# Three of the four combination steps in two rounded parts of y, the late clears on ScalarE, the output copy behind all w2 loads

## The edit

Three parts. (1) In steps 0, 1 and 2, y is split: ScalarE writes `y_hi`, y rounded to F32R, and VectorE writes `y_lo`, the rest, also F32R. `to_out` is now F32R, and `combine` does two F32R matmuls (hi, lo) for each half of the slots; step 3 keeps its fp32 matmul. ScalarE's copy for step d stands behind its gelu of step d+1. (2) `w1_got` of steps 2 and 3 is cleared by ScalarE, ahead of its switch to gelu, and no longer by GpSimd. (3) SyncE's queue loads the w2 of experts 0 to 5 ahead of the wait for the gathers, then experts 6 and 7, and last the copy of x to the output.

```diff
+        y_hi = sb("y_hi", [PAIRS, 2, H], F32R)
+        y_lo = sb("y_lo", [PAIRS, 2, H], F32R)
-        to_out = sb("to_out", [PAIRS, D, SLOTS])
+        to_out = sb("to_out", [PAIRS, D, SLOTS], F32R)
...
@@ SyncE
             for e in range(E):
-                if e == E // 2:
+                if e == E - 2:
                     for d in range(D):
                         sp.wait_ge(w1_in[d], 16)
                 sp.dma_start(w2_sb[:, e, :, :], w2[e].rearrange("(f p) c -> p f c", p=P)).then_inc(w2_in[e], 16)
-                if e == E // 2 - 1:
-                    for g in range(XG):
-                        sp.wait_ge(x_in[g], 16)
-                    sp.dma_start(out_tiles, x_sb[:, :, :]).then_inc(copied, 16)
+            for g in range(XG):
+                sp.wait_ge(x_in[g], 16)
+            sp.dma_start(out_tiles, x_sb[:, :, :]).then_inc(copied, 16)
...
@@ GpSimd
-            for d in range(2, D):
-                g.memset(w1_got[:, d, :], 0.0).then_inc(far_clear, 1)
...
             def gather(d):
-                if d < 2:
-                    pool.wait_ge(cleared, 2)
-                else:
-                    pool.wait_ge(far_clear, 2)
+                pool.wait_ge(cleared, d + 1)
                 pool.wait_ge(indexed, d + 1)
...
@@ TensorE
             def combine(d):
                 pe.wait_ge(paired, d + 1)
-                pe.wait_ge(y_set, d + 1)
-                for t in range(ST):
-                    nc.tensor.matmul(OUT[t], to_out[:, d, t * P:(t + 1) * P], y[:, d % 2, :],
-                                     start=(d == 0), stop=(d == D - 1)).then_inc(combined, 1)
+                if d == D - 1:
+                    pe.wait_ge(y_set, d + 1)
+                    for t in range(ST):
+                        nc.tensor.matmul(OUT[t], to_out[:, d, t * P:(t + 1) * P].bitcast(F32), y[:, d % 2, :],
+                                         start=False, stop=True).then_inc(combined, 1)
+                else:
+                    pe.wait_ge(y_hi_set, d + 1)
+                    pe.wait_ge(y_lo_set, d + 1)
+                    for t in range(ST):
+                        nc.tensor.matmul(OUT[t], to_out[:, d, t * P:(t + 1) * P], y_hi[:, d % 2, :], start=(d == 0), stop=False)
+                        nc.tensor.matmul(OUT[t], to_out[:, d, t * P:(t + 1) * P], y_lo[:, d % 2, :],
+                                         start=False, stop=False).then_inc(combined, 1)
...
@@ ScalarE
             for t in range(ST):
                 nc.scalar.activation(base[:, t, :], first_two[:, :], ACT.Identity, scale=inactive[:, t:t + 1],
                                      bias=unused[:, t:t + 1]).then_inc(base_set, 1)
+            clear_got(2)
+            clear_got(3)
             act.wait_ge(warmed, 1)
...
+            def round_y(d):
+                act.wait_ge(y_set, d + 1)
+                if d >= 2:
+                    act.wait_ge(combined, ST * (d - 1))
+                nc.scalar.copy(y_hi[:, d % 2, :], y[:, d % 2, :]).then_inc(y_hi_set, 1)
+
             for d in range(D):
                 gelu(d)
+                if d >= 1:
+                    round_y(d - 1)
...
@@ VectorE
+            def rest_y(d):
+                dve.wait_ge(y_hi_set, d + 1)
+                v.tensor_tensor(y_lo[:, d % 2, :], y[:, d % 2, :], y_hi[:, d % 2, :], ALU.subtract).then_inc(y_lo_set, 1)
...
             take_y(0)
             for d in range(D):
                 v.tensor_scalar(to_out[:, d, :], slot1[:, :], pairs[:, d, 3:4], None, ALU.is_equal).then_inc(paired, 1)
+            rest_y(0)
...
             take_y(1)
+            rest_y(1)
             link(v.tensor_scalar(fine[:, :], faults[:, :], 0.0, None, ALU.is_le))
             v.tensor_reduce(fine_sum[:, :], fine[:, :], AX_X, ALU.add).then_inc(summed_up, 1)
             take_y(2)
+            rest_y(2)
             take_y(3)
```

More of the change, by code:

```diff
@@ L246, in adaln_ffn_kernel @@
         far_in = sem("far_in")
-        far_clear = sem("far_clear")
         inactive_set = sem("inactive_set")
@@ L281, in adaln_ffn_kernel @@
         y_set = sem("y_set")
+        y_hi_set = sem("y_hi_set")
+        y_lo_set = sem("y_lo_set")
         added = sem("added")
```

## The program it belongs to

```python
# x: (32, 64, 256) f32, cond: (32, 256) f32, router_w: (8, 256), w1: (8, 256, 1024), w2: (8, 1024, 256)
c = cond[:, None, :] + cumsum(relu(x) * 0.001, axis=1)
fl = floor(c)
spikes = (fl - concatenate([floor(cond)[:, None, :], fl[:, :-1, :]], axis=1)) / 0.001   # mostly zero
x_flat = spikes.reshape(2048, 256)
probs = softmax(x_flat @ router_w.T)                      # 8 experts
top_v, top_i = top_k(probs, 2);  top_v /= sum(top_v)
for k in range(2):                                        # expert capacity C = 640
    # tokens are put into their expert's buffer in order, those beyond C are dropped
    h = gelu(einsum('ech,ehf->ecf', expert_in, w1))       # exact gelu
    y = einsum('ecf,efh->ech', h, w2)
    out += y[token's slot] * gate[:, None]
return x + out.reshape(32, 64, 256)
```

## Where the time went without the edit

| | |
|---|---|
| time, median of 3 (lowest to highest) | 72.16 us (72.02 to 72.26) |
| profiled execution, its own time | 71.76 us |
| its span in the trace | 70.0 us |
| PE busy | 54.5 us (78%) |
| DVE / ACT / POOL busy | 37.6 / 22.9 / 19.5 us |
| DMA moved | 14.82 MB |

### Its profile

How to read it: one execution, slowest core, us unless ns; L and a number is a source line. 1 busy time by engine, 2 the same in 40 slices (tenths; PEclk the granted TensorE clock), 3 DMA queues, 4 the chain that set the end, 5 groups by cost and what they waited for, 6 DMA issues and landing times.

```text
span 70.0 us, 1283 instructions
## 1 busy us (share of the span) xinstructions
PE 54.5 (78%) x435; PEld 33.6 (48%) x435; DVE 37.6 (54%) x167; ACT 22.9 (33%) x55; POOL 19.5 (28%) x55
## 2 busy tenths in 40 slices
PE   3947992799949982259969999999999999995000
PEld 1303340444516581135429668976696654662000
DVE  0493399788599849998789925960310020025000
ACT  0699144067581027997002300660024000000000
POOL 5899679000000700004766820000000000000730
PEclk9999999999999999555699999999999999999996
DMA  0599999999999993000177960799999930000130
GB/s 0 166 360 294 363 348 349 349 334 347 349 347 376 388 381 117 0 0 0 31 192 255 321 232 14 176 382 315 368 354 342 350 123 0 0 0 0 30 101 9
DMA packets 13545, 14.82 MB, mean 212 GB/s; under 512 B 652, under 2 KB 13046, under 8 KB 13536
## 3 DMA queue, kind: packets, MB, share of 16 engines
q1 hardware_dynamic: 12608, 12.62, 55.6%
q0 software_dynamic: 816, 2.01, 9.2%
q10 hardware_dynamic: 112, 0.07, 0.4%
HBM read 13.08 MB, written 2.36 MB: 220 GB/s over the span
## 4 chain that ended last, share of the span: by engine, by line
PE 27%; DMA 26%; DVE 14%; issue 10%; ACT 6%; POOL 6%; SPq 4%; ACTq 2%; POOLq 0%; DVEq 0%
DMA w_sb<-in_L_ffn_w_dram 18%; DMA w_got<-in_L_ffn_w_dram,w_index 8%; PE bank L495 8%; PE bank L546 6%; PE bank L654 5%; DVE rate L837 4%; SPq L346 4%; POOL out_dram L470 3%; ACT w_got L737 3%; POOL w_got L451 3%; PE bank L663 2%; PE bank L501 2%; ACT L737 2%; PE bank L512 2%; ACTq L733 1%
## 5 line engine op out<-in xcount | busy, mean ns | idle before, releaser
L654 PE MATMUL bank<-w_sb,spare_sb 128*64 128x256 f32 x128 | 15.3, 383 | 0.1
L654 PEld LDWEIGHTS bank<-w_sb,spare_sb 128*64 128x64 f32 x128 | 9.0, 137 | 5.3 <-DMA w_sb<-in_L_ffn_w_dram 0.6
L767 ACT ACTIVATE spare_sb<-bank 128x512 f32<-128x512 f32 x8 | 4.8, 597 | 16.0 <-PE bank L638 16.0
L495 PE MATMUL bank<-rate,cum_seq 128*128 128x512 f32 x16 | 8.5, 611 | 1.8 <-DVE rate L837 1.7
L482 PE MATMUL bank<-ones_b 128*128 128x512 bf16 x23 | 8.8, 522 | 1.1 <-POOL ones_b L374 1.1
L978 DVE TENSOR_SCALAR rate<-bank,pair_gate 128x256 f32<-128x256 f32 x4 | 1.9, 484 | 14.0 <-PE bank L654 14.0
L470 POOL DMA_INDIRECT out_dram<-floors,out_index x2 | 2.0, 1010 | 24.6 <-DVE floors L1056 24.3
L754 ACT ACTIVATE spikes<-bank 128x256 bf16<-128x256 f32 x16 | 6.0, 379 | 7.3 <-PE bank L512 7.1
L638 PE MATMUL bank<-ev_pair,w_got 128*128 128x128 f32 x64 | 7.8, 278 | 0.6 <-DMA w_got<-in_L_ffn_w_dram,w_index 0.6
L638 PEld LDWEIGHTS bank<-ev_pair,w_got 128*128 128x128 f32 x64 | 7.5, 192 | 1.2 <-DMA w_got<-in_L_ffn_w_dram,w_index 1.1
L876 DVE TENSOR_SCALAR floors<-bank 128x512 bf16<-128x512 f32 x8 | 5.5, 689 | 3.4 <-PE bank L501 3.1
(11 more groups left out here) (171 smaller groups left out, 74.4 us busy)
## 6 DMA issues: line engine op xcount, KB each, us to landing
w_sb<-in_L_ffn_w_dram SPq DMA_DIRECT2D x8, 1024.0 KB, 11.0
x_sb<-in_x_dram SPq DMA_DIRECT2D x8, 256.0 KB, 4.8
out_dram<-x_sb SPq DMA_DIRECT2D x1, 2048.0 KB, 14.3
cond<-in_cond_dram ACTq DMA_DIRECT2D x2, 32.0 KB, 2.2
w_got<-in_L_ffn_w_dram,w_index POOLq DMA_INDIRECT x4, 5.8
cond<-in_cond_dram SPq DMA_DIRECT2D x1, 32.0 KB, 2.0
x_rows<-in_x_dram,out_index POOLq DMA_INDIRECT x2, 3.7
out_dram<-floors,out_index POOLq DMA_INDIRECT x2, 3.0
```

Source lines behind the costliest of these rows:

```text
L495: nc.tensor.matmul(CUM[g % 4][:, 0:GW], cum_seq[:, :], rate[:, g % RING, :, :].rearrange("p j c -> p (j c)"), start=True, stop=False)
L654: mm = nc.tensor.matmul(Y[d % 2][at, :], hT[:, d % 2, f, at], w2_sb[:, 2 * d + side, f, :], start=(f == 0), stop=(f == FC - 1))
L767: nc.scalar.activation(hT[:, d % 2, half * CH:(half + 1) * CH, :].rearrange("p f n -> p (f n)"), HID[d % 2][half][:, 0:CH * PAIRS], ACT.Ge ...
```

## Forecast, written ahead of the run

From about 37 to 64 us TensorE's own work was taken as the bound. Savings of 0.8 + 0.5 + 0.5 + 0.25 = 2.05 us were to bring 72.16 us to about 70.2 us, range 69.6 to 71.4 us.

## Measured

The edit saved 3.6% of the run time.

The kernel after takes 69.53 us (69.52 to 69.75), the kernel before beside it 72.21 us (72.02 to 73.17). The ratio is 0.9644, with a 95% interval of 0.9613 to 0.9675, so the change gains 2.6 us. The forecast was 70.2 us. The profiled execution after took 69.52 us, with a span of 67.7 us.

What follows compares the result with a forecast made beforehand.

Steps and rivals of the forecast that it cites:

- The last project loses its wait for w2, 0.8 us: In TensorE's last project (4.45 us against 3.67 us), loading two more w2 ahead of the gathers removes the gap: about 0.8 us.
- The first two combinations save 0.5 us each: Combinations of steps 0 and 1: four F32R matmuls in 0.52 us replace about 1.0 us of fp32, saving about 0.5 us each.
- The third saves 0.25 us, as the last y must still be made: Step 2's combination covers 0.48 us of VectorE making the last y; TensorE then waits a little, so 0.25 us is counted.
- The gains add up: Over the whole kernel, the savings of the w2 load and the three combinations sum to 2.05 us.
- The clears cost nothing: The two clears go where ScalarE has 5.21 us idle ahead of its first gelu, and should cost nothing.
- The copy of x lands near 58.3 us and is not waited for: Last in SyncE's queue, the copy lands near 58.3 us; active rows are written from about 62 us, leaving nearly 4 us.
- The forecast's way to a slower kernel: The copy, now last, lands only at about 65 us and the final writes wait: 73.1 us; chance of slower 0.06.

## Afterwards

### Why the prediction was right in direction and about a fifth short in size

The forecast was a gain of 2.05 us, to 70.2 us (72.16 us less 2.05 us is 70.11 us, so its sum and its time are 0.1 us apart); measured were 2.6 us, to 69.53 us, just below the lower end of the forecast's range, 69.6 us. By the traces 0.78 us came from the w2 load and 0.92 us from the three shorter combinations. The rest, 0.9 us, came from what the forecast had put at zero: the two clears that left GpSimd. The combinations had been put 0.33 us too high, which hides part of that miss, so that the total came this near is in part luck.

In the kernel before, GpSimd's two memsets ran from 10.43 to 12.28 us, and a VectorE operation that takes 0.42 us otherwise lasted 2.67 us beside them, with TensorE waiting 1.70 us for it. All five traces with the memsets in that place had one rate operation (VectorE's `rate` out of x) of 2.20 to 2.67 us, and the four traces without them there had none over 0.43 us. With the clears put back into the new kernel the ratio to before went from 0.9576 (0.9472 to 0.968) to 0.9758 (0.9683 to 0.9833) on the same chip, which is 1.3 us; by the medians it is 0.85 us (69.38 and 70.23 us). With them on GpSimd but run 2.4 us earlier, when VectorE had no operation from SBUF to SBUF, the ratio was 0.9613 (0.9535 to 0.969). So it is where in time they stand and not the engine.

The Trainium skill, page "SBUF — State Buffer", section "Who interferes with whom", says that VectorE and GpSimd share one pair of ports, that whoever issues first has it for its whole instruction while the other waits, and that a tensor_scalar can be one of the VectorE operations that use it. The traces agree as to who is held up and until when (the operation ends at 12.5 us, the memsets at 12.2 to 12.3 us); they do not show the ports, and as the operation's record starts ahead of the memset's they do not show who was first.

Point by point:

- *The last project loses its wait for w2, 0.8 us.* Right: 4.38 us became 3.60 us, start to start, which is 0.78 us. With the new order of loads alone the last project ran without a gap, and from the first hidden step to the verdict matmul, the small matmul behind the last combination, were 26.23 us instead of 27.00 us.
- *The first two combinations save 0.5 us each.* A little too much: 0.40 and 0.38 us. The forecast took eight bf16 matmuls in 1.05 us as the pace, 0.52 us for four. The F32R ones run at 0.11 to 0.12 us each once they run, but the first takes 0.22 us until the second starts, and a combination comes to 0.57 and 0.68 us.
- *The third saves 0.25 us, as the last y must still be made.* Right in kind, too large: 0.14 us. The last fp32 combination starts 0.75 us behind the start of the third, when VectorE has the last y ready (60.02 + 0.48 us).
- *The gains add up.* Right for the loads and the combinations together, and only together: with the two parts of y alone the same stretch took 27.13 us, no less than before, as the last project then needed 5.44 us for 3.60 us of work, waiting for w2. The new order of loads is what lets 0.92 us of shorter combinations count. The two together, without the clears, gave a ratio of 0.9758, which is 1.75 us, against 0.78 + 0.92 = 1.70 us from the traces.
- *The clears cost nothing.* They cost ScalarE nothing that is waited for (its idle time ahead of gelu went from 5.21 to 3.50 us), but the step looked only at where the work goes to, and not at what it was doing where it came from. This is the step that failed. It is worth 0.85 to 1.3 us by the runs above; on the first chip 2.57 us (the ratio) less 1.70 us leaves 0.9 us.
- *The copy of x lands near 58.3 us and is not waited for.* Right: 58.5 us, with 3.4 us left. The forecast's way to a slower kernel did not come about.

Why does the pair of traces show only 0.45 us from the clears? TensorE's first pair of 128x512 fp32 matmuls took 1.12 us in the trace of before, and 1.91 us in that of after and in most others:

```profile
6.77 1.12 PE L495 MATMUL bank<-rate,cum_seq 128*128 128x512 f32 x2
```

```profile
7.24 1.91 PE L491 MATMUL bank<-rate,cum_seq 128*128 128x512 f32 x2
```

With that head start VectorE was held up in its second rate operation, not its first, so one group less was left to do when it was let go; it was let go at the same time in both cases (12.56 and 12.51 us). The first lane map (the matmuls that prepare the gathers) then started at 30.58 us, against 31.82 to 31.86 us in the four other traces with the memsets in that place. So the hold had cost this trace of before about 1.25 us less than those; how many of the timed executions had such a head start is not known. Further, the chain reached the gathers 0.64 us earlier after, but three filler matmuls (matmuls of ones that fill a wait of TensorE) ahead of the first hidden step took 1.38 us instead of 0.81 us, and took 0.3 us of it back. The granted clock while they ran was 1.00 before, and 0.57 after, thus mostly the lower of TensorE's two levels (1.2 and 2.4 GHz); from 30.0 to 36.5 us it was 0.64 before and 0.50 after. Ahead of that, from 24 to 30 us, TensorE had been busy for 2.97 us before and 2.35 us after:

```profile
35.41 0.81 PE L482 MATMUL bank<-ones_b 128*128 128x512 bf16 x3
```

```profile
35.27 1.38 PE L478 MATMUL bank<-ones_b 128*128 128x512 bf16 x3
```

That profiled execution of before, at 71.76 us, was also quicker than the median of 72.21 us.

### What to carry to other kernels

When work leaves an engine, look at what ran beside it in its old place: an operation whose maximum is several times its median (408/416/2203 ns) names the victim, and the engine whose instruction ends as it ends is the suspect, which a run with that instruction moved can confirm. It can be enough to move that work in time and leave it on its engine. Where two resources come close to a tie, such as a load and the engine that uses it, price a change of either one both alone and with the other: here the shorter combinations were worth nothing alone, and 0.9 us together with the earlier loads.

### What the runs showed of the hardware that was not expected

- GpSimd's memsets held VectorE up through two instructions on end, 1.85 us of memset and 2.2 to 2.7 us of a 0.42 us operation, also where the record of the operation starts ahead of the first memset's (10.31 against 10.38 us). In the trace of before it starts at 9.89 us, 0.54 us ahead, and at its usual length would have ended before the memset's record starts; when the hold sets in the records do not show. GpSimd's indirect DMA alone held up nothing: a rate operation inside its 1.25 us took 0.43 us.
- F32R matmuls of 256 columns follow each other after 0.11 to 0.12 us, where an fp32 one of that shape costs 0.5 us. The Trainium skill, page "FP8 and Floating Point Precision", section "TensorE Precision Notes", gives true fp32 four passes through the array; the ratio here agrees.
- The same pair of matmuls at the start, 1.12 us in one execution and 1.91 us in another (0.96 and 1.71 us from start to start), had a granted clock of 1.00 from 5.5 to 10 us both times. The Trainium skill, page "TensorE: Matmul & The Clock Gate", section "What's actually happening", says that how many matmuls run at the lower clock at a kernel's start varies from run to run; the durations here agree with such a spread, while the granted clock of these two traces does not show it.
